# Perceiver block on one core: first transposes and fourth scores between queries and keys, one weight split behind the last scaling

### What does this kernel compute?

```python
x = x + cross_attention(layernorm(x), ctx_1024, Wq, Wk, Wv, Wo)   # x: 16 x 64 x 256, ctx: 16 x 1601 x 256
x = x + self_attention(layernorm(x), qkv_w, qkv_b, out_w, out_b)  # 16 heads of 16, 64 tokens, ALiBi bias
x = x + experts(layernorm(x), gate_w, gate_bias, w1, w3, w2, sw1, sw3, sw2)

def self_attention(x, ...):
    q, k, v = split(x @ qkv_w.T + qkv_b)               # per head
    scores = q @ k.T / sqrt(16) + alibi
    return merge(softmax(scores) @ v) @ out_w.T + out_b

def experts(x, ...):                                   # 8 routed (top 2) and 2 shared
    for e in range(8):
        y += gate[e] * ((silu(x @ w1[e].T) * (x @ w3[e].T)) @ w2[e].T)
    return y + (silu(x @ sw1.T) * (x @ sw3.T)) @ sw2.T
```

### What was edited?

On GpSimd, `expert_weights(0, 0)` moves from behind the second `shift` to behind the last `normalise`. On TensorE, the transposes of tile 0's probabilities and the scores of tile 3 move from the loop to between the second and third `make_qk`. ScalarE and VectorE take their results in an order that goes with it, and the product with the values of tile 0 waits for ScalarE's keys alone, that of tile 1 for VectorE's.

```diff
 (GpSimd)
             shift(1)
-            expert_weights(0, 0)
             normalise(0)
             shift(2)
             for i in range(NT):
...
                 if i < NT // 2:
                     add_bout(NT // 2 + i)
+                if i == NT - 2:
+                    expert_weights(0, 0)
 (ScalarE)
             take_q(1)
+            take_prT(0)
+            exp(2)
             take_k(0)
             act.wait_ge(wv_in, 16)
             for i in range(NT):
-                take_prT(i)
+                if i >= 1:
+                    take_prT(i)
...
-                if i + 2 < NT:
+                if 1 <= i < NT - 2:
                     exp(i + 2)
                 take_oT(i)
 (VectorE)
             sums(1)
+            scores(3)
+            sums(2)
             take_k(1)
-            for i in range(NT + 1):
-                if 1 <= i < NT - 1:
+            for i in range(1, NT + 1):
+                if 2 <= i < NT - 1:
                     sums(i + 1)
-                if i >= 1:
-                    residual(i - 1)
+                residual(i - 1)
 (TensorE, multiply_v)
                 elif i == 0:
                     pe.wait_ge(kd_act_ready, 4)
+                else:
                     pe.wait_ge(kd_dve_ready, 4)
 (TensorE)
             scores(2)
-            for n in range(4):
-                if n >= 2:
-                    pe.wait_ge(qT_ready, n - 1)
+            make_qk(0)
+            make_qk(1)
+            transpose_probs(0)
+            scores(3)
+            for n in range(2, 4):
+                pe.wait_ge(qT_ready, n - 1)
                 make_qk(n)
...
-                if i < NT:
+                if 1 <= i < NT:
                     transpose_probs(i)
-                if i + 3 < NT:
+                if 1 <= i < NT - 3:
                     scores(i + 3)
                 if i < NT:
                     multiply_v(i)
```

### What does the profiler show before the change?

How to read it: one execution, slowest core, us unless ns; L and a number is a source line. 1 busy time by engine, 2 the same in 40 slices (tenths; PEclk the granted TensorE clock), 3 DMA queues, 4 the chain that set the end, 5 groups by cost and what they waited for, 6 DMA issues and landing times. The chain is left out here.

```text
span 1574.0 us, 25624 instructions
## 1 busy us (share of the span) xinstructions
PE 1541.9 (98%) x8912; PEld 1267.5 (81%) x8912; DVE 1198.5 (76%) x1777; ACT 1030.6 (65%) x1746; POOL 912.1 (58%) x590
## 2 busy tenths in 40 slices
PE   7899999999999999999999999999999999889999
PEld 6688888888888888888888888888888876568888
DVE  4778787887778787878788878787878798875555
ACT  4767766777677666776677667666776766653332
POOL 3756665766666666666665656666666655741220
PEclk9999999999999999999999999999999999999999
DMA  6202020111111111111111111111111100201110
GB/s 214 79 14 76 12 78 11 54 37 44 46 45 37 54 37 53 37 42 48 43 47 43 47 43 47 43 48 43 48 42 48 35 13 18 62 18 45 40 40 27
DMA packets 61925, 73.03 MB, mean 46 GB/s; under 512 B 4080, under 2 KB 60656, under 8 KB 61808
## 3 DMA queue, kind: packets, MB, share of 16 engines
q1 hardware_dynamic: 61808, 71.53, 14.8%
HBM read 70.47 MB, written 1.05 MB: 45 GB/s over the span
## 5 line engine op out<-in xcount | busy, mean ns | idle before, releaser
L315 POOL TENSOR_TENSOR pT_lo<-pex,pT_hi 128x512 fp32r<-128x512 f32 (+1 forms) x416 | 566.2, 1362 | 460.3 <-ACT pT_hi L414 456.9
L408 ACT ACTIVATE sT<-ps_s 128x512 f32<-128x512 f32 x416 | 247.9, 596 | 369.4 <-DVE smax L568 312.1
L568 DVE TENSOR_TENSOR smax<-ps_s,smax 128x512 f32<-128x512 f32 (+1 forms) x352 | 241.4, 686 | 164.6 <-PE ps_s L681 159.9
L525 DVE TENSOR_TENSOR acc<-acc,pex 128x512 f32<-128x512 f32 (+1 forms) x352 | 343.3, 975 | 0.2
L702 PE MATMUL ps_o<-pT_hi,ctx_hi 128*128 128x512 f32 x832 | 332.2, 399 | 3.0 <-POOL pT_lo L315 2.9
L681 PE MATMUL ps_s<-qk_hi,ctxT_hi 128*128 128x512 f32 x832 | 333.0, 400 | 2.0 <-ACT sT L408 1.4
L681 PE MATMUL ps_s<-qk_lo,ctxT_hi 128*128 128x512 f32 x832 | 324.6, 390 | 0.0
L681 PE MATMUL ps_s<-qk_hi,ctxT_lo 128*128 128x512 f32 x832 | 324.1, 390 | 0.0
L702 PE MATMUL ps_o<-pT_lo,ctx_hi 128*128 128x512 f32 x768 | 299.4, 390 | 0.0
L702 PE MATMUL ps_o<-pT_hi,ctx_lo 128*128 128x512 f32 x768 | 299.3, 390 | 0.0
L557 DVE TENSOR_TENSOR pex<-sT,ps_m 128x512 f32<-128x512 f32 x416 | 280.9, 676 | 19.7 <-PE ps_m L722 14.6
(11 more groups left out here) (181 smaller groups left out, 1887.0 us busy)
## 6 DMA issues: line engine op xcount, KB each, us to landing
ctxT_raw<-in_ctxT_dram SPq DMA_DIRECT2D x64, 416.0 KB, 3.6
ctx_raw<-in_ctx_dram SPq DMA_DIRECT2D x64, 384.0 KB, 3.7
w_raw<-in_experts_dram SPq DMA_DIRECT2D x10, 768.0 KB, 4.8
ctx_raw<-in_tail_dram SPq DMA_DIRECT2D x16, 128.0 KB, 4.4
wq<-in_Wq_dram SPq DMA_DIRECT2D x2, 512.0 KB, 6.2
wkT<-in_WkT_dram SPq DMA_DIRECT2D x2, 512.0 KB, 7.0
ctx_raw<-in_tail_dram SPq DMA_DIRECT2D x16, 64.0 KB, 4.4
wv<-in_Wv_dram SPq DMA_DIRECT2D x1, 1024.0 KB, 7.0
```

The lines of the kernel that those rows point to most:

```text
L315: pool.tensor_tensor(pT_lo[0:w, m0 % NH_, :], pex[0:w, m0 % NP_, :], pT_hi[0:w, m0 % NH_, :].bitcast(F32), ALU.subtract).then_inc(lo_done, 1)
L408: act.activation(sT[:, c, :], ps_s[:, BANK[c], :], ACT.Copy).then_inc(s_ready, 1)
L525: dve.tensor_tensor(acc[0:wk, :], q, p, ALU.add).then_inc(acc_done, 1)
L568: dve.tensor_tensor(smax[0:w, :], ps_s[0:w, BANK[c], :], before, ALU.max).then_inc(max_done, 1)
```

### How long did it take before?

| | |
|---|---|
| time, median of three | 1576.78 us |
| the profiled execution: time, span | 1575.79 us, 1574.0 us |
| TensorE, VectorE busy | 98%, 76% of the span |
| ScalarE, GpSimd busy | 65%, 58% of the span |
| 1345 to 1363 us (head): TensorE, VectorE, GpSimd busy of 18 us | 15.61, 13.67, 12.91 us |
| 1363 to 1396 us (tiles): TensorE, VectorE, GpSimd busy of 33 us | 24.48, 28.68, 25.59 us |
| 1396 to 1418 us (first expert, router): TensorE busy, granted clock | 22.00 of 22 us, 0.84 |

### Did it help?

New time over old: 1.0025, so close to no change.

| | before | after |
|---|---|---|
| time, median of nine | 1576.68 us (1575.78 to 1579.24) | 1580.9 us (1579.87 to 1581.09) |
| the profiled execution: time, span | 1575.79, 1574.0 us | 1581.05, 1579.3 us |
| mean granted clock of TensorE there | 0.998 | 0.996 |

The ratio is 1.0025, 95% interval 1.0015 to 1.0034: slower by 4.2 us by the medians, which is small but clear of the noise. The sum forecast was 1580.1 us. The two profiled executions lie 5.3 us apart, since that of before is among its fastest. To see where the time came from, follow the same event through both traces.

A forecast was written before the change was run, and what follows sets the result against it. The prediction took VectorE's nearly gapless work in attention (about 4.65 us a tile) and a tail without slack as bounds. It summed 1576.8 - 0.1 (head) + 3.4 (tail) = 1580.1 us, range 1577.0 to 1583.0.

The forecast's parts named there:

- The tail loses about 3.4 us: Tail: inverse roots and x2 normalisations wait behind GpSimd's 3.5 us low-weights instruction, moving the whole end by about 3.4 us.
- No slack behind it: After the four x2 normalisations: TensorE's transposes and the experts' first products follow without slack, so the whole end moves.
- The reordered head gains 0 to 0.3 us: Head: first product with the values starts at about the old 1360.4, fifth scores as before; 0 to 0.3 us gained.
- The chance that VectorE's chain slips through between the two GpSimd instructions: Tail, strongest way to the other side: VectorE's chain gets through there and the head's 0.3 us stays, giving 1576.5 us.
- A longer gap on TensorE may move its low-clock stretch by a microsecond or two either way: TensorE: a longer gap may shift its low-clock stretch, a microsecond or two either way; not a term of the sum.

### Why the prediction held, and where its sum was off

The main cause of the loss, shown: GpSimd's 3.4 us subtraction of weights, moved directly behind the last scaling, holds VectorE's small addition of 128x4 for 3.35 us instead of 0.16, and nothing on the way from there to the experts has slack. With the same subtraction in the same place, but started after VectorE's normalisations, the kernel took 1576.86 us beside 1577.2 for the kernel before (ratio 0.9997, 0.9988 to 1.0006). With the subtraction moved and the head left as before, it took 1580.48 us.

- *The tail loses about 3.4 us.* Right, and by the mechanism forecast: two rows of the kernel before already showed VectorE products that took 1.15 and 3.46 us and ended with a GpSimd instruction. The trace after shows 3.19 us more for that addition, and the experts' first product late by the same. The Trainium skill, on its page "SBUF — State Buffer", section "Who interferes with whom", says that a VectorE instruction with two SBUF inputs contends with a GpSimd instruction that reads SBUF, and that one of the two stands for the whole of the other. The traces agree: 3.35 us beside 3.43 us.
- *No slack behind it.* Right: the normalisations, the low part of the rows and the first expert's product are 5.06, 5.07 and 5.08 us later than before, in a trace that was 1.87 us late ahead of the hold.
- *The reordered head gains 0 to 0.3 us.* Wrong, by little: the first product with the values starts 1.81 us later, of which 1.61 were there when the products that make the values ended, so the head lost 0.2 us, and the three other traces of this order with the subtraction out of the head show the same 0.2. VectorE got the scores of the fifth tile no earlier, as forecast. The keys taken by ScalarE, delayed by the two inserted groups of work, let that first product start just behind its old place.
- *The chance that VectorE's chain slips through between the two GpSimd instructions.* One product does get done at the boundary (0.50 us, ending as the scaling ends); the next operation stands. With two subtractions in a row, the held operation was done at the boundary between them and the next one stood again, 3.35 us each.
- *A longer gap on TensorE may move its low-clock stretch by a microsecond or two either way.* This term was put into the range and left out of the sum, and as far as the traces show the sum is short by it. The held addition and the reordered head make 3.5 us (3.2 and 0.3) beside the 3.3 forecast; that they come so near is partly luck, as the hold was put 0.2 us too high and the head 0.4 too low. The low clock came mostly in another place than that gap: the largest piece of the trace, 1.6 us, lies in the values' products. Behind the gap, in two other traces with the moved subtraction, TensorE idled 2.97 and 2.98 us before its transposes and ran them at 1.2 GHz (in the first trace of the changed kernel it waited 1.36 us and ran them at full clock); the low part of the rows came 4.5 us later there, counted from the last scaling, instead of 3.2, but by the second expert 0.9 of these 1.3 us had come back. The changed kernel's medians, 1580.9 us in one measurement and 1582.21 in another, stand 0.8 and 2.1 us above the forecast 1580.1, inside the range up to 1583.0.

What stays open: why the changed kernel has a half-clock stretch in the values' products, which TensorE runs ahead of all that the change moved. It cost 1.6 us in the trace of the changed kernel. All four traces with the new order and the subtraction out of the head have it (5.20 to 5.43 us for these products); the trace of the kernel before and the two with one half of the change have not (3.77 us). So it may go with the change, by a way that no run shows.

The two parts of the change also belong together. With the reordered head, but the subtraction at its old place, TensorE's early transposes wait 1.22 us for the first scaling, which stands behind the subtraction; that kernel took 1578.38 us. Taking the subtraction out of the head is what the new order needs; where it was put costs the time. With that cost avoided, the new order gains nothing that the measurement can tell: 1576.86 us beside 1577.2.

### What carries over to other kernels?

Before a long GpSimd instruction is moved into a gap of GpSimd's own, look at what VectorE does in that gap: in these traces small products and additions with both inputs in SBUF, and a tensor-scalar operation, stood until GpSimd was done; where they lie on the chain, the gap is no gap. Rows of the kernel before show this for nothing: a tiny operation whose duration is far above its usual and that ends with GpSimd's. Let the long instruction wait until those small operations are done; here that took back the loss (1576.86 us beside 1577.2 before).

### What did the runs show of the hardware?

- A VectorE reciprocal and a statistics operation ran at their usual 0.16 and 0.43 us beside GpSimd's scaling, and an addition with one input in PSUM took 0.42 us there (0.41 beside an idle GpSimd). Operations with two inputs in SBUF were held (0.50 and 1.15 us beside the scaling, 3.35 beside the subtraction, instead of 0.16), and so was a tensor-scalar operation with SBUF data alone (1.40 us beside a scaling, 3.35 beside the second of two subtractions, instead of 0.17).
- A stall of 3 us on VectorE cost 4.5 us at first where TensorE, idle because of it, resumed at half clock: eight transposes took 2.21 and the next eight 1.92 us there, against 1.65 and 1.04 in the trace in which they ran at full clock. By the second expert 0.9 us of that had come back, in traces whose later half-clock stretch was shorter (some 3 us instead of 7).
